# Eight transposes moved ahead of a weighted-value chunk on TensorE, in a fused windowed attention and expert kernel

**Profiler page.** One profiled execution on the slowest core, in us unless ns is written; L12 is line 12 of the kernel. 1 busy time (PEld: TensorE's weight loads), 2 busy tenths in 40 slices (PEclk: granted clock), 3 DMA queues, 4 the chain that ended last, 5 costly groups with the idle time before them and its releaser, 6 DMA issues.

```text
span 1081.5 us, 54691 instructions
## 1 busy us (share of the span) xinstructions
PE 1007.5 (93%) x24452; PEld 865.9 (80%) x24452; DVE 843.0 (78%) x1890; ACT 573.2 (53%) x809; POOL 429.2 (40%) x370
## 2 busy tenths in 40 slices
PE   4657999999999999999999999999999999999967
PEld 2446888888888888888888888888888888888856
DVE  2545888888888888888888788888888888888842
ACT  4545555655655555565555556555555565555320
POOL 3375344344344343444434344443443443443210
PEclk9778999999999999999999999999999999999989
DMA  5431233333331233332223333322323332222210
GB/s 195 104 80 36 87 82 95 88 101 101 101 82 65 77 83 99 101 101 82 67 75 89 94 101 101 91 67 85 82 81 101 101 101 71 75 78 62 62 40 39
DMA packets 157289, 92.47 MB, mean 86 GB/s; under 512 B 139680, under 2 KB 139808, under 8 KB 156704
## 3 DMA queue, kind: packets, MB, share of 16 engines
q1 hardware_dynamic: 157088, 89.25, 28.6%
HBM read 55.16 MB, written 16.78 MB: 67 GB/s over the span
## 4 chain that ended last, share of the span: by engine, by line
PE 89%; POOL 3%; ACT 2%; issue 2%; DVE 1%; SPq 1%; DMA 1%; DVEq 0%
PE bank_a L312 36%; PE bank_b L362 18%; PE bank_c L312 17%; PE bank_b L341 14%; PE bank_a L371 5%; POOL x_split L973 1%; POOL down_split L939 1%; SPq L248 1%; DMA v_diag<-v_t 1%; POOL up_split L939 0%; DMA ident<-ident_in 0%; ACT up_split L541 0%; ACT raw L621 0%; ACT x_split L621 0%; DVE w_split L704 0%
## 5 line engine op out<-in xcount | busy, mean ns | idle before, releaser
L362 PEld LDWEIGHTS bank_b<-prob_t,v_diag 64*64 64x64 f32 x4608 | 192.8, 135 | 61.7 <-issue 45.8
L362 PE MATMUL bank_b<-prob_t,v_diag 64*64 64x96 f32 (+2 forms) x4608 | 208.3, 241 | 27.6 <-DVE attn L731 13.1
L312 PE MATMUL bank_a<-down_split,mid_split 128*128 128x264 f32 (+1 forms) x1536 | 215.5, 290 | 1.4 <-issue 0.8
L946 POOL TENSOR_TENSOR prob<-prob,row_inv 128x512 f32<-128x512 f32 x128 | 134.7, 1052 | 175.3 <-DVE row_inv L801 174.2
L312 PEld LDWEIGHTS bank_a<-down_split,mid_split 128*128 128x128 f32 x1536 | 195.5, 190 | 8.3 <-issue 1.8
L312 PE MATMUL bank_a<-up_split,ht_split 128*128 128x512 f32 x768 | 193.8, 402 | 3.0 <-DVE ht_split L836 3.0
L341 PEld LDWEIGHTS bank_b<-k_sb,q_diag 32*32 32x32 f32 x16384 | 155.6, 105 | 47.3 <-issue 42.4
L341 PE MATMUL bank_b<-k_sb,q_diag 32*32 32x32 f32 x16384 | 171.5, 195 | 12.1 <-issue 9.7
L312 PEld LDWEIGHTS bank_a<-up_split,ht_split 128*128 128x128 f32 x768 | 140.6, 189 | 33.3 <-ACT ht_split L636 3.4
L952 POOL TENSOR_TENSOR ctx_split<-raw,ctx_split 128x1024 fp32r<-128x1024 f32 x31 | 73.7, 2376 | 184.3 <-ACT ctx_split L602 184.3
L808 DVE STREAM_TRANSPOSE prob_t<-prob 128x768 f32<-128x768 f32 x128 | 124.2, 970 | 23.9 <-POOL prob L946 23.8
(11 more groups left out here) (74 smaller groups left out, 1264.6 us busy)
## 6 DMA issues: line engine op xcount, KB each, us to landing
v_diag<-v_t SPq DMA_DIRECT2D x128, 132.0 KB, 3.2
raw<-x SPq DMA_DIRECT2D x32, 512.0 KB, 4.5
resid_pair<-x SPq DMA_DIRECT2D x32, 512.0 KB, 5.2
out<-resid_pair SPq DMA_DIRECT2D x32, 512.0 KB, 2.7
raw<-ctx SPq DMA_DIRECT2D x31, 512.0 KB, 3.3
prob_t<-up_w SPq DMA_DIRECT2D x1, 1024.0 KB, 6.3
resid_pair<-up_w SPq DMA_DIRECT2D x1, 1024.0 KB, 5.4
v_diag<-down_w SPq DMA_DIRECT2D x1, 1024.0 KB, 7.5
```

Source lines behind the costliest of these rows:

```text
L312: return nc.tensor.matmul(dst, st[:, s, st_cols], mv[:, m, mv_cols], start=start and n == 0, stop=stop and n == 2)
L362: last = nc.tensor.matmul(bank_b[2 + m % 2][rows, lo * PW:hi * PW], value_blocks(b)[rows, n, :], prob_t[rows, at:at + (hi - lo) * KT], sta ...
L946: nc.gpsimd.tensor_tensor(weights_of(m), weights_of(m), row_inv[:, cols].unsqueeze(2).broadcast_to([P, CT, KT]), ALU.mult).then_inc(prob_d ...
```

**Old kernel.**

- median of 3 runs: 1084.71 us (1083.28 to 1084.99)
- profiled execution: 1083.28 us, span 1081.5 us
- granted TensorE clock, mean: 0.978
- TensorE matmul busy: 1007.5 us, 93%
- TensorE weight load busy: 865.9 us, 80%
- VectorE busy: 843.0 us, 78%
- ScalarE busy: 573.2 us, 53%
- GpSimd busy: 429.2 us, 40%

**Reference program.**

```python
q = Wq @ layernorm(x) + bq;  k = Wk @ ctx + bk;  v = Wv @ ctx + bv
k_win, v_win = windows of 16 positions of k and v        # [B, H, hd, T, W]
attn = softmax(einsum('bhdt,bhdtw->bhtw', q, k_win) * hd ** -0.5)
x = x + Wo @ einsum('bhtw,bhdtw->bhdt', attn, v_win) + bo
n = layernorm(x)
w_full = renormalised top 2 of softmax(n @ gate_w.T)     # [tokens, 8]
out = x + sum over e of w_full[:, e] * (n @ lora_A[e].T @ lora_B[e].T)
```

**Modification.** On TensorE the transposes of the normalised rows of `old` (blocks 0 to 3, then 4 to 7) move from behind weighted chunk 2 of `prev` to ahead of it. The wait for the inputs of that chunk stands between the two halves of the transposes, before the wait for scores chunk 1. Without a `cur` (at the end of the program) weighted chunk 3 follows chunk 2 directly. The other engines' programs are the same.

```diff
                         last = project_pass(n, bank_c, 2, ctx_split)
                     last.then_inc(v_done, 1)
-                if prev:
-                    open_weighted(prev, 2)
-                    weighted_chunk(prev, 2)
                 if old:
                     pe.wait_ge(xn2_done, old.count(1, 1))
                     if old.c >= 1:
                         pe.wait_ge(result_done, old.count(2, -1))
                     transposes(bank_a, xn2, range(0, 4)).then_inc(xt_done, 1)
+                if prev:
+                    open_weighted(prev, 2)
                 if cur:
                     open_scores(cur, 1)
                 if old:
                     if old.c >= 1:
                         pe.wait_ge(result_done, old.count(2, 0))
                     transposes(bank_a, xn2, range(4, FK)).then_inc(xt_done, 1)
-                if prev and not cur:
-                    open_weighted(prev, 3)
-                    weighted_chunk(prev, 3)
+                if prev:
+                    weighted_chunk(prev, 2)
+                    if not cur:
+                        open_weighted(prev, 3)
+                        weighted_chunk(prev, 3)
                 if cur:
                     scores_chunk(cur, 1)
                 if ahead:
```

**Forecast.** The prediction took TensorE, busy 93% of the span, to set the time. From 1084.7 us it took 3.7 for cheaper joints and added 1.0 for pauses: 1082.0 us, 8 times in 10 between 1077.5 and 1088.0.

**After the run.** New time over old: 1.0072, so slower.

| | before | after |
|---|---|---|
| median | 1084.53 us (1083.28 to 1084.99, 4 runs) | 1092.97 us (1090.92 to 1093.71, 4 runs) |
| ratio to before | 1 | 1.0072, 95% interval 1.0057 to 1.0087 |
| span of the profiled execution | 1081.5 us | 1089.1 us |
| granted TensorE clock, mean | 0.978 | 0.978 |

What follows compares the result with a forecast made beforehand.

Steps and rivals of the forecast that it cites:

- That TensorE is the bound, and its inputs are there in time: Steady state: TensorE busy 93% of the span; normalised rows and second mixture add ready before the projection ends near 535.8.
- Two joints fewer a step are worth 0.12 us, 3.7 us in all: Projection to transposes, weighted to scores: fewer switches between full-array work and tiles; 0.12 us over 31 steps, 3.7 us less.
- The pause in the scores would give back about 1 us: Scores chunk 1: 1.08 us pause without releaser, seemingly late instructions; adds about 1 us back to the time.
- The rival: Weighted chunk directly before scores: pauses sooner or 0.5 us longer, about +6 us, no gain; slower by over 0.2%: 0.24.

**Why the prediction was wrong.**

The prediction was 1082.0 us, slightly faster, with a range of 1077.5 to 1088.0. The kernel took 1093.0 us, 0.72% more than before (0.57 to 0.87%), so it became slower and lies outside the range.

**Main cause.** TensorE's instructions come to it in blocks of 256, one DMA packet of 16 KB each. A block that is used up before the next one has come leaves TensorE standing. The change put the instruction-dense weighted chunk (72 instructions in 1.5 us) directly before the densest group, the scores (256 in 1.2 us), where the transposes (about 18 instructions in 1.0 us) had stood. A block that begins in front of the scores and ends in them is now begun closer to them, and used up in up to 0.7 us less: in the step near 540 us in 2.38 us before and in 1.68 us after. By this, pauses in scores chunks grew from 9.7 us in 12 to 22.7 us in 23.

What made new pauses is plainest in a pair of later steps, with the boundary at place 203 of the 256 instructions of the scores chunk before and at 201 after. Before, the block was begun 1.78 us ahead of the scores, and the packet with the next one started 1.59 us ahead, while the store of the finished batch was under way; TensorE crossed the boundary without a stop. After, the block was begun 1.17 us ahead, the packet started only when the last packet of that store had ended, 0.02 us ahead of the scores, and TensorE stood for 1.16 us.

That it is this and no property of the new order was shown by moving the block boundaries with instructions that do nothing of use, in kernels without the waits that another wait already implies, so that the boundaries hardly wander. With the boundaries in an early part of the scores chunk, old order against new took 1073.4 against 1066.1 us; with them at two thirds of the chunk (and a slower start, the same for both), 1094.1 against 1101.7 us.

**That TensorE is the bound, and its inputs are there in time.** Right. From 134 to 976 us TensorE waited for no other engine and no data in either kernel; all its listed pauses there are "issue".

**Two joints fewer a step are worth 0.12 us, 3.7 us in all.** This was the gain in the prediction's sum. Right in kind and too small. From the start of the value projection to the scores it takes 3.87 us instead of 4.02 us, 0.15 us less. With no pauses, undisturbed steps of the new order took 30.39 us, those of the old order 30.55 and 30.68 us in turn; in the latter the scores chunk itself takes 1.35 instead of 1.22 us, which the new order does away with. Over the whole kernel, with the boundaries in the early part of the scores chunk, it is 7.3 us. Of the joints, the Trainium skill ("TensorEngine Tiling (Array Packing)", Key Properties) says that changing the tiling mode drains TensorE. A step had three such changes at this place and now has two, as projection and transposes both use the full array; the 0.15 us are in keeping with that, but no run tried it alone. Where the 0.13 us in every second step of the old order come from was not tried.

**The pause in the scores would give back about 1 us.** This is the step that failed. I saw the pause, said that it looked like late instructions, and put its growth at 1 us in the sum, without working out where else such pauses would come. The nine steps that had one in both kernels did give back 1.0 us (7.2 us of pauses before, 8.2 after). The growth came from steps that had none: in the twelve steps that follow, the pauses in this scores chunk went from 0.3 to 11.3 us. As a step is 1541 instructions, 5 over six blocks, the boundary wanders 5 places back each step. In the steady stretch of the old order it cost a pause, but for one of 0.3 us, only while it stood in the last fifth of the scores chunk or just behind it. In the new order it still does so at place 151 of 256. The term was 1 us in the sum; the pauses in scores chunks grew by 13.0 us, and all "issue" time of TensorE by 13.7 us.

**The rival: pauses that begin sooner or last 0.5 us longer in some 12 steps, no gain, 1090 us.** It had this mechanism, the dense weighted chunk directly before the scores. Its total was near partly by luck, as two of its terms were off in opposite directions: the gain was there (about 7 us), and the pauses cost 14 us where it had 6, mostly by becoming more.

**Why a block comes late.** Two things take part. The first is the short time in which TensorE uses up the block before it. At places 251 to 236 of the scores chunk it is enough by itself: in the kernel after the packet there starts within 0.3 us of the moment at which TensorE begins that block, with the store over, and TensorE still stands for 0.6 to 1.1 us. The second is other DMA traffic. By the DMA packets' own records in the kernel after, near 541 us, the 512 KB store of the finished batch keeps the DMA engines busy until 540.87 us. The block's packet starts at 540.88 and takes 0.93 us, and TensorE goes on at 543.09. In all pauses of this scores chunk in the steady stretch, TensorE goes on 2.2 to 3.1 us after the packet starts. In the new order with the boundaries at two thirds of the scores chunk, cutting the store to 8 of 128 rows took the pauses of the scores chunks from 28.1 to 3.8 us and the kernel from 1101.7 to 1086.5 us, though 9.8 us came back at another boundary, in a weighted chunk. On the blocks, the Trainium skill ("Runtime: NRT & Kernel Launch", Instruction fetch mechanics) says that instructions are fetched in 16 KiB blocks of 256 by a DMA queue of the sequencer's own; the packets of 16 KB and the distance of 256 agree. The same section calls the cost of crossing a boundary mostly hidden; here it was not, with pauses of up to 2.0 us in the scores chunks of the kernel after, and the measurement decides. What sets the moment at which a packet starts stays open, apart from the part of the store: at the pauses of the kernel after it was 0 to 4 us after TensorE began the block before it.

**What to carry to other kernels.**

Where an engine runs a long written-out program and the profile shows pauses put down to "issue" inside its densest group, count the instructions between them: here every pause a multiple of 256 apart was a block of instructions that came late. Two dense groups back to back can then be dearer than their durations say, and reordering for cheaper joints should be judged with the boundaries at fixed places (a step padded or trimmed to a multiple of the block), or else an accident of alignment, worth 13 us in 1086 here, hides a gain of 7. When moving boundaries, follow all of them, as one that leaves a harmless place can be replaced by one that costs more. Keeping large stores away from the moment at which the next block is fetched is worth a try; here only a store cut short was run, not one moved.

**What the runs showed of the hardware that was not expected.**

- Waits on a semaphore that has long been reached are not free: with 432 of them in a row, 216 instructions, TensorE stood for 19.8 us before its next group, where it had waited 0.7 us. 54 matmuls of 32x32, 216 instructions, moved the boundaries as far and cost next to nothing: the old order with the same marks took 1073.39 us with them and 1085.13 us with the waits.
- A pause costs more than its length. After the pause of 2.82 us in the run with 38 matmuls added, the granted clock was 0.50 (1.2 GHz of 2.4 GHz) for nearly 6 us, and the 12 full-array matmuls that follow took 2.93 us where the same group took 1.69 us at the full clock. The windows of the pause and of the two groups behind it (stretch; length; busy time by engine; clock; DMA):

```profile
211.30:215.30 4.00, 1.22 (x123) 1.11 (x122) 0.75 (x8) 1.24 (x2) 2.13 (x2) 0.89 0.30 122
215.30:218.40 3.10, 3.06 (x18) 2.82 (x18) 2.48 (x8) 0.63 (x1) 0.64 (x1) 0.50 0.02 5
218.40:221.20 2.80, 2.80 (x37) 2.75 (x36) 2.62 (x8) 0.00 (x0) 0.74 (x2) 0.50 0.00 0
```

In the kernel after the pauses of scores chunks stayed at 2.0 us or less. From 134 to 976 us the granted clock was 1.00 in both kernels, so this took no part in the loss of the steady stretch. From 40 to 134 us it was 0.84 before and 0.80 after, and may have a part in the 2.9 us that the start adds; that was not tried.
